# When the transposes of gathered rows and the gathers themselves are issued in a pairwise-interaction tower

**Trace summary.** How to read it: one execution, slowest core, us unless ns; L and a number is a source line. 1 busy time by engine, 2 the same in 40 slices (tenths; PEclk the granted TensorE clock), 3 DMA queues, 4 the chain that set the end, 5 groups by cost and what they waited for, 6 DMA issues and landing times.

```text
span 939.6 us, 11423 instructions
## 1 busy us (share of the span) xinstructions
PE 883.1 (94%) x4592; PEld 282.7 (30%) x4592; DVE 585.5 (62%) x500; ACT 139.8 (15%) x209; POOL 485.1 (52%) x518
## 2 busy tenths in 40 slices
PE   0389999999999999999999999999999999999997
PEld 0122222333333333333333333333333333222222
DVE  0146677667755577767774477767774457777850
ACT  0020200202022120020020311002021212002001
POOL 6777777777777556656664336656664410000000
PEclk9999999999999999999999999999999999999999
DMA  9411111121111111111110001111110000000000
GB/s 343 141 26 27 28 27 27 26 47 27 28 27 27 23 20 22 24 39 22 22 24 17 15 12 23 25 36 28 21 23 16 16 7 1 1 2 20 1 1 0
DMA packets 21018, 29.60 MB, mean 32 GB/s; under 512 B 9188, under 2 KB 9316, under 8 KB 20840
## 3 DMA queue, kind: packets, MB, share of 16 engines
q0 software_dynamic: 16384, 16.81, 9.3%
q1 hardware_dynamic: 4576, 12.07, 3.5%
q10 hardware_dynamic: 8, 0.01, 0.0%
HBM read 27.79 MB, written 1.06 MB: 31 GB/s over the span
## 4 chain that ended last, share of the span: by engine, by line
PE 73%; POOL 19%; issue 6%; DMA 1%; ACT 0%; DVE 0%; DVEq 0%; ACTq 0%
PE y L495 39%; PE acc L509 20%; POOL rows L274 19%; PE y L538 6%; PE y L553 3%; PE spin L481 3%; PE spin L520 1%; PE y L543 1%; PE y L562 1%; DMA ids_sb<-ids 0%; DMA rows<-tbl,ids_sb 0%; ACT h L377 0%; DVE prod L452 0%; DVEq L190 0%; ACT h L389 0%
## 5 line engine op out<-in xcount | busy, mean ns | idle before, releaser
L452 DVE TENSOR_TENSOR prod<-y,xt 128x1024 f32<-128x1024 f32 x496 | 584.9, 1220 | 321.0 <-PE y L495 321.0
L274 POOL DMA_INDIRECT rows<-tbl,ids_sb x512 | 484.4, 946 | 270.8 <-issue 147.7
L495 PE MATMUL y<-xt,kw 64*128 64x512 f32 x1984 | 498.5, 620 | 4.7 <-ACT xt L329 4.7
L509 PE MATMUL acc<-prod,ones_strip 128*32 128x512 f32 x1984 | 265.1, 606 | 0.6 <-DVE prod L452 0.6
L495 PEld LDWEIGHTS y<-xt,kw 64*128 64x128 f32 x1984 | 172.4, 187 | 289.5 <-issue 282.8
L329 ACT COPY xt<-spin 128x512 f32<-128x512 f32 x64 | 37.5, 586 | 462.3 <-PE spin L481 455.4
L509 PEld LDWEIGHTS acc<-prod,ones_strip 128*32 128x32 f32 x1984 | 39.1, 108 | 190.0 <-issue 185.7
L481 PE MATMUL spin<-ident,rows 128*128 128x128 f32 x256 | 43.8, 295 | 45.5 <-DMA rows<-tbl,ids_sb 36.3
L481 PEld LDWEIGHTS spin<-ident,rows 128*128 128x128 f32 x256 | 28.0, 145 | 99.3 <-issue 55.7
L538 PE MATMUL y<-h_in,w_sb 128*128 128x512 f32 x128 | 57.1, 599 | 0.7 <-ACT h_in L358 0.7
L538 PEld LDWEIGHTS y<-h_in,w_sb 128*128 128x128 f32 x128 | 23.7, 190 | 34.2 <-issue 30.1
(11 more groups left out here) (19 smaller groups left out, 41.8 us busy)
## 6 DMA issues: line engine op xcount, KB each, us to landing
rows<-tbl,ids_sb POOLq DMA_INDIRECT x512, 2.4
kw<-pair_k SPq DMA_DIRECT2D x14, 512.0 KB, 10.4
w_sb<-w SPq DMA_DIRECT2D x1, 1024.0 KB, 13.4
sums<-z_sums SPq DMA_DIRECT2D x4, 256.0 KB
w_sb<-w SPq DMA_DIRECT2D x1, 512.0 KB, 14.0
z_in<-sums SPq DMA_DIRECT2D x8, 64.0 KB
kw<-pair_k SPq DMA_DIRECT2D x1, 384.0 KB, 17.1
ids_sb<-ids SPq DMA_DIRECT2D x1, 256.0 KB, 2.6
```

The costliest lines, as they stand in the source:

```text
L274: pool.indirect_dma_start(out=rows[:, s, c, h, :], out_offset=None, in_=tables[f], in_offset=bass.IndirectOffsetOnAxis(ap=ids_sb[:, t, c * ...
L452: nc.vector.tensor_tensor(prod[:, n % PROD_SLOTS, :, :], y_banks[u % Y_SLOTS][:, :, :], x, ALU.mult).then_inc(y_read, 1)
L495: last = nc.tensor.matmul(y[:, h, :], kw[part, d, :], xt[part, slot_of(t, units[h][0] // 2), :], start=True, stop=True)
L509: last = nc.tensor.matmul(acc[32 * q:32 * q + 32, :], ones_strip[:, 30 - 2 * s:62 - 2 * s], prod[:, (N_STEPS * t + u // 2) % PROD_SLOTS, u ...
```

**Starting point.**

| what | value |
|---|---|
| time, median of 3 (lowest, highest) | 941.12 us (941.09, 941.42) |
| profiled execution: its own time, its span | 941.37 us, 939.6 us |
| PE busy | 883.1 us, 94% |
| VectorE (DVE) busy | 585.5 us, 62% |
| GpSimd (POOL) busy | 485.1 us, 52% |
| ScalarE (ACT) busy | 139.8 us, 15% |
| PE busy in 0 to 25, 25 to 50, 50 to 75, 75 to 100 us | 1.09, 10.26, 21.11, 22.98 us |
| PE busy from 300 to 900 us | all of it |
| PE waiting for gathered rows, whole span | 36.3 us in 11 waits, the longest 18.9 us |
| gather (L274), mean busy, and start to start in the first tile | 946 ns, 1.25 us |

**Computes.**

```python
e = jnp.stack([tbl_0[ids[:, 0]], ..., tbl_31[ids[:, 31]]], axis=1)      # (2048, 32, 64)
II, JJ = np.triu_indices(32, k=1)
z = jnp.sum(e, axis=-1)
outer = jnp.einsum('bpd,pde,bpe->bp', e[:, II, :], kernels, e[:, JJ, :])
h = jnp.concatenate([z, outer, dense_ctx], axis=1)                      # 32 + 496 + 16 columns
h = jnp.maximum(h @ W_top1 + b_top1, 0.0)                               # 512
h = jnp.maximum(h @ W_top2 + b_top2, 0.0)                               # 256
y = h @ W_top3
```

**Modification.** The plan is made by step instead of by group. In the first tile couples 9 to 14 are transposed three steps ahead of their first use and couple 15 nine steps ahead of the last inner steps; the eight couples of the second tile follow at steps 84, 89, ... 119. In later tiles couple j of 16 stands before step floor(7.75 j) + 2, which is an odd step for half of them, so between the two steps of a group. Field sums of the first tile move from step 82 to step 116. There are eight row buffers instead of four. Each gather of a tile after the first also waits until VectorE has done a given number of steps. ScalarE's wait for the biases stands at its first use.

```diff
-GATHER_SLOTS = 4
+GATHER_SLOTS = 8
...
+def first_step_of_couple(k):
+    return min(d for d, (kind, a, _) in enumerate(STEPS) if kind == "pair" and a >= k)
+
+
+AHEAD = XT_SLOTS - COUPLES
+FIELDS_STEP = {0: N_STEPS - 8}
+MLP_STEPS = (8, 16, 24, 32)
+
+
+def first_tile_work():
+
+    work = {d: [] for d in range(N_STEPS)}
+    for k in range(COUPLES):
+        d = first_step_of_couple(k)
+        work[d if k <= 8 else d - 3 if k < COUPLES - 1 else step_at("inner", SETS - 1, 0) - 9].append(("transpose", 0, k))
+    for s, d in enumerate((first_step_of_couple(4), step_at("inner", 1, 0) - 6, step_at("inner", 2, 0) - 8,
+                           step_at("inner", SETS - 1, 0) - 7)):
+        work[d].append(("extra", 0, s))
+    for j in range(AHEAD):
+        work[N_STEPS - 5 * (AHEAD - j)].append(("transpose", 1, j))
+    return work
+
+
+def later_tile_work(t):
+
+    work = {d: [] for d in range(N_STEPS)}
+    for j in range(COUPLES):
+        n = COUPLES * t + AHEAD + j
+        if n < COUPLES * TILES:
+            work[j * N_STEPS // COUPLES + 2].append(("transpose", *divmod(n, COUPLES)))
+    for d, what in zip(MLP_STEPS, (("mlp1", t - 1, 0), ("mlp1", t - 1, 1), ("mlp2", t - 1, 0), ("mlp3", t - 1, 0))):
+        work[d + GROUP].append(what)
+    work[6].append(("extra", t, 0))
+    for s in range(1, SETS):
+        work[step_at("inner", s - 1, 2) + 10].append(("extra", t, s))
+    return work
...
 def plan(t):
 
-    at = {g: [] for g in range(N_GROUPS)}
-    if t == 0:
...
-        for k in range(ahead + 1):
-            first = min(d for d, (kind, a, _) in enumerate(STEPS) if kind == "pair" and a >= k)
-            before_step.setdefault(first, []).append(("transpose", 0, k))
-        for j in range(1, 16):
-            at[12 + 3 * j].append(("transpose", *divmod(ahead + j, COUPLES)))
...
-                at[j * N_GROUPS // 16].append(("transpose", *divmod(n, COUPLES)))
...
+    work = first_tile_work() if t == 0 else later_tile_work(t)
+    work[FIELDS_STEP.get(t, 82)].append(("fields", t, 0))
     order = []
...
+    for d in range(N_STEPS):
+        order += work[d]
+        order.append(("step", t, d))
+        if d % GROUP == GROUP - 1:
+            g = d // GROUP
+            if g > 0:
+                order.append(("sum", t, g - 1))
+            elif t > 0:
+                order.append(("sum", t - 1, N_GROUPS - 1))
...
+STEPS_BEFORE = {}
+for _n, _what in enumerate(PLAN):
+    if _what[0] == "transpose":
+        STEPS_BEFORE[_what] = sum(what[0] == "step" for what in PLAN[:_n])
+GATHER_LEAD = 20
+
+
+def steps_before_gather(n, i):
+
+    return STEPS_BEFORE[("transpose", *divmod(n, COUPLES))] - GATHER_LEAD + i
...
+                            if t > 0:
+
+                                pool.wait_ge(y_read, steps_before_gather(n, ROWSETS * h + c))
                             pool.indirect_dma_start(
...
-                if t > 0 and pair == 0:
+                if t == 0 and pair == 0:
+
+                    act.wait_ge(small_loaded, 48)
+                elif pair == 0:
...
-            act.wait_ge(small_loaded, 48)
```

More of the change, by code:

```diff
@@ L96, in last_step_of_couple @@
     return out
-FIELDS_GROUP = 40
-def plan(t):
-    at = {g: [] for g in range(N_GROUPS)}
-    if t == 0:
-        before_step = {}
-        ahead = 8
-        for k in range(ahead + 1):
-            first = min(d for d, (kind, a, _) in enumerate(STEPS) if kind == "pair" and a >= k)
-            before_step.setdefault(first, []).append(("transpose", 0, k))
-        for j in range(1, 16):
-            at[12 + 3 * j].append(("transpose", *divmod(ahead + j, COUPLES)))
[L113 to L117, removed]
-                at[j * N_GROUPS // 16].append(("transpose", *divmod(n, COUPLES)))
[L119 to L132, removed]
-    order = []
[L134 to L142, removed]
```

**Predicted.** TensorE was taken to bound the kernel from about 56 us on, except for seven first-tile waits of 5.5 us. The sum was 941.1 - 3.8 + 4.0 = 941.3 us; the forecast was 941.2 us, range 938.6 to 943.3.

**After the run.** Change in run time: +0.19%.

| | before | after |
|---|---|---|
| median | 941.01 us | 942.85 us |
| lowest to highest | 940.86 to 941.42 | 942.56 to 943.11 |
| ratio to before, 95% interval | | 1.0019 (1.0014 to 1.0025) |
| profiled execution, its time and span | 941.37, 939.6 us | 943.32, 941.5 us |

The change costs 1.8 us. The profiled executions are 0.5 us (after) and 0.4 us (before) above their medians, so places in the two traces are compared rather than spans.

The account below looks back on a forecast made before the run.

Parts of the forecast that it names:

- no measurable change: Whole kernel: the sum of the terms, 941.3 us against 941.1 before; chance of the same time 0.54.
- 3.8 us gained in the first tile: First tile's end on TensorE: 3.98 us of steps and a sum done before the last awaited transpose, less 0.2 us for its split.
- 4.0 us lost in the later ones: Later tiles on TensorE: 20 transposes between two steps of a group cost 0.2 us each, 4.0 us.
- the last awaited couple: Couple 7 of the second tile, 24th gathered: its transpose moves from behind 116 steps to behind step 118, rows landing unchanged.
- the 245.1 I had counted on: First tile's end: rows of the 24th gathered couple still land at about 245.1 us, GpSimd keeping 1.25 us per gather.
- Pacing the gathers and having eight buffers: Gathers: paced and with eight buffers, they change nothing for TensorE, since rows arrive over ten steps ahead.
- a wait on each gather slows GpSimd by 0.1 us apiece: Second tile's first eight couples: 64 gathers slowed, 24th couple lands 6.4 us later, 947.7 us; slower in all 0.18.
- ScalarE no longer waits for the biases: ScalarE's start: the wait goes, but couples 2 to 4 wait for gathers behind it, so nothing is left of that.

**Why the prediction was right, and which term was off.**

I had forecast 941.2 us (the sum itself gave 941.3), no measurable change, from two terms that nearly cancel: 3.8 us gained in the first tile, 4.0 us lost in the later ones. The time is 942.85 us, 1.8 us slower and within the range of 938.6 to 943.3. The words "no measurable change" did not hold: the interval of the ratio, 1.0014 to 1.0025, is clear of 1. The loss was 4.0 us as forecast, the gain only 2.5, and 0.3 us came on top that I had put at nothing: 941.0 + 4.0 - 2.5 + 0.3 = 942.8 us.

**The cause of the slowdown, forecast and shown.** Half of the later tiles' transposes stand between the two steps of a group. Each such split costs TensorE 0.20 us: alone, a step takes 1.06 us up to the next operation, while two in a row take 1.92, so the second adds only 0.86. Twenty of them cost 4.02 us between the same two places of the two traces. With them alone put into the old kernel it took 945.04 us against 941.04; with them alone taken out of the new one, 938.84 us, 4.0 us less; with twenty more, 946.93 us, another 4.1. What was read from a single split group in the old trace held exactly.

The weight loads show where the 0.2 us may sit. In the timeline of the weight loads (PEld) of the changed kernel, those of each new kind of matmul begin together with its first matmul, after the last start of the kind before, so none is loaded ahead across a change of kind:

```profile
108.05 0.30 PEld L520 LDWEIGHTS y<-xt,kw 64*128 64x128 f32 x4 [0.84 <-issue]
109.11 0.42 PEld L506 LDWEIGHTS spin<-ident,rows 128*128 128x128 f32 x4 [0.76 <-issue]
109.70 0.30 PEld L520 LDWEIGHTS y<-xt,kw 64*128 64x128 f32 x4 [0.17 <-issue]
```

The pair step uses 64-row weights, the transpose 128x128 ones, the sum 128x32. A page of the Trainium skill, "TensorEngine Tiling (Array Packing)", section "Key Properties", says that changing the tiling mode drains TensorE. The trace agrees in this, that time is lost at each change of form and grows with their number; no run here tells a drain from a weight load that could not start early.

**The first tile's gain, right in kind and too large.** From 98 us on there were seven waits for gathered rows, 5.5 us in all. Two are left: one of 1.53 us, at a transpose that did not wait before, and one of 0.18 us at the transpose that moves three steps down. I took 3.8 us for the gain. The two traces show 2.4 us, and two traces of executions at their medians, one with the old first tile and one with the new, show 2.6 (259.95 - 257.33 us at the same place), so about 2.5. With the later tiles' splits removed the kernel was 2.2 us faster than before, which is this gain less the 0.3 us at the end.

The step that failed was looking at the last awaited couple alone, as if TensorE could use all the time up to it because 5.5 us of waits go. The couple before it, transposed ahead of step 114, is reached 1.5 us too early, because the field sums, 3.4 us of work, had moved behind it to step 116. TensorE waits there, and then has the field sums and the steps up to 118 still to do. It reaches the last transpose at 246.24 us (245.18 + 1.06), 1.1 us after the 245.1 I had counted on, and starts it at 246.49. When the field sums were moved ahead of both, to step 106, neither wait was left and the transpose started at 245.29 us. Against the same execution with the old first tile the gain was then 3.3 us (259.95 - 256.67), and the kernel took 942.13 us, 0.7 less than the changed one.

**What was to cost nothing.** Pacing the gathers and having eight buffers was forecast as neutral, with a chance that a wait on each gather slows GpSimd by 0.1 us apiece. From the second tile on, TensorE takes 675.23 us with the splits removed, paced and with eight buffers, exactly as in the old kernel, unpaced and with four. The first gather started at 3.77 us against 3.63, and the last awaited one, 191 gathers on, at 242.81 against 242.66: the pace was the same, and nothing of the 0.1 us apiece came. But the waits were not free. With them alone taken out the kernel took 942.51 us, 0.34 less, and the traces have 0.3 us more between the last store's issue and the end of the span in every kernel that has them; by what mechanism is open. ScalarE no longer waits for the biases, and TensorE's wait for it is now one for rows (8.5 us instead of 9.0); I see no gain from it, but no run tried that edit alone.

**What to carry to other kernels.**

Where an engine is fully busy, the order of its work has a price even if the work is the same: count how often the kind of matmul changes, and put odd jobs where it changes anyway. To size a gain from removed waits, walk through all waits of the stretch with the new order; moved filler work (here 3.4 us of field sums) can leave an earlier wait unfilled. Before comparing places in two traces to tenths of a us, see how far each profiled execution is from its kernel's median. Two terms of 4 us that cancel leave a result that either one's small error decides.

**What the runs showed of the hardware.**

- A change of matmul form on TensorE costs from the start of one kind to the start of the next: 1.06 us for one pair step against 0.86 us for each further one of the same kind. The excess is the same 0.20 us in the old kernel and in every kernel with splits, whatever the gathers do beside it.
- In the first 50 us TensorE's matmuls take nearly twice as long as later: in the old kernel 1.12 us for a transpose at 45 us against 0.66 at 67 us, and 3.78 us for two steps against 1.99, as if at the lower of its two levels, 1.2 GHz instead of 2.4. The granted clock reads 1.00 there all the same, from 25 to 50 us; from 56 to 60 us it reads 0.57, and two steps take 3.57 us; then it is 1.00 and all is fast. Ahead of it TensorE mostly waited for rows. Whether the transpose at 55 us is already fast differs between executions (0.66 or 1.11 us), and with it everything behind by 0.8 us. That reaches the end only in the kernel with no wait for rows behind it, the one with the field sums at step 106: its executions took 941.6 to 941.8 us at a mean granted clock of 0.998, 942.0 to 942.3 at 0.993 and 942.4 to 942.6 at 0.996, while the changed kernel's medians at these readings are within 0.05 us of each other.
- An indirect gather of 128 rows costs GpSimd 0.95 us and comes every 1.25 us, and a satisfied wait ahead of each adds nothing that shows. The pace differs a little between executions: 239.0 us from the first to the 192nd in two of them, 238.6 in two others, with and without waits.
- A gather takes longer beside a 256 KB store. The last awaited gather of the first tile took 3.63 us from its issue to its landing in the changed kernel, where the old one had 2.44. The chain of waits of the changed kernel has it so:

```profile
242.81 3.63 DMA rows<-tbl,ids_sb
```

The store of the field sums, 256 KB, now goes out at that time, and the last gather is slower in every kernel where it does. In the other three kernels with the field sums at step 116 this gather took 3.58, 3.58 and 3.71 us; in the old kernel with only the splits added, whose field sums stayed at step 82, it took 2.32. With the field sums at step 106 the rows were there by 245.29 us for an issue at 242.48, so in 2.8 us or less. In the changed kernel it cost at most the 0.18 us that TensorE then waited.
